# A four-layer graph network: a linear stage put six tiles behind its attention, half-row turns put inside a chunk of products, the next attention's second logits put into the stage before

**Trace summary.** One profiled execution on the slowest core, in us unless ns is written; L12 is line 12 of the kernel. 1 busy time (PEld: TensorE's weight loads), 2 busy tenths in 40 slices (PEclk: granted clock), 3 DMA queues, 4 the chain that ended last, 5 costly groups with the idle time before them and its releaser, 6 DMA issues. The chain is left out here.

```text
span 2530.6 us, 37828 instructions
## 1 busy us (share of the span) xinstructions
PE 2335.7 (92%) x14612; PEld 1551.3 (61%) x14612; DVE 1649.3 (65%) x3265; ACT 999.0 (39%) x1817; POOL 43.5 (2%) x90
## 2 busy tenths in 40 slices
PE   5799979999989999999879999978899899999998
PEld 2344436654445555555446599877555699996655
DVE  7876555335457777678787487665442579994377
ACT  1533352322123333334322266555221467773231
POOL 0000000000000000000000000000000000000000
PEclk8999989999999999999989999998999999999999
DMA  2111153111012223121320065334000256661031
GB/s 86 44 44 66 44 158 111 34 59 46 10 77 81 98 65 109 53 98 39 141 88 12 21 217 168 114 117 150 21 32 1 91 206 226 228 207 51 32 98 43
DMA packets 59924, 226.81 MB, mean 90 GB/s; under 512 B 7319, under 2 KB 9883, under 8 KB 59626
## 3 DMA queue, kind: packets, MB, share of 16 engines
q1 hardware_dynamic: 55258, 204.06, 23.5%
q0 software_dynamic: 4496, 20.40, 2.6%
HBM read 202.72 MB, written 21.72 MB: 89 GB/s over the span
## 5 line engine op out<-in xcount | busy, mean ns | idle before, releaser
L800 ACT ACTIVATE room_logit<-room_logit,room_peak 128x1280 f32<-128x1280 f32 x200 | 272.6, 1363 | 259.1 <-DVE room_peak L864 257.4
L745 PE MATMUL ps<-ident,room_logit 128*128 128x128 f32 x2000 | 268.5, 284 | 51.6 <-ACT room_logit L800 30.1
L864 DVE CUSTOM_DVE_ANT_0 room_logit<-room_logit,room_logc 128x1280 f32<-128x1280 f32 x186 | 276.2, 1485 | 9.3 <-DMA room_logc<-logc_d 0.2
L745 PEld LDWEIGHTS ps<-ident,room_logit 128*128 128x128 f32 x2000 | 231.9, 145 | 70.4 <-ACT room_logit L800 49.7
L854 DVE SCALAR_TENSOR_TENSOR room_logit<-room_s_row,room_d_most,room_s_row_fifth 128x1280 f32<-128x1280 f32 x134 | 207.1, 1546 | 4.1 <-ACT room_s_row_fifth L806 2.7
L765 PE MATMUL ps<-feat,t3a_pt_hi 128*128 128x128 f32 x1600 | 195.6, 278 | 0.1
L765 PEld LDWEIGHTS ps<-feat,t3a_pt_hi 128*128 128x128 f32 x1600 | 189.1, 195 | 0.5 <-issue 0.3
L767 PE MATMUL ps<-slots,t1a_pt_hi 128*128 128x512 f16 x400 | 152.3, 381 | 0.0
L768 PE MATMUL ps<-slots,t1a_pt_hi 128*128 128x512 f16 x400 | 152.1, 380 | 0.0
L769 PE MATMUL ps<-slots,t1a_pt_lo 128*128 128x512 f16 x400 | 152.1, 380 | 0.0
L765 PE MATMUL ps<-feat,t2a_pt_hi 128*128 128x192 f32 x800 | 139.3, 330 | 0.0
(11 more groups left out here) (367 smaller groups left out, 4908.4 us busy)
## 6 DMA issues: line engine op xcount, KB each, us to landing
room_logc<-logc_d SPq DMA_DIRECT2D x98, 640.0 KB, 4.0
room_logc<-bare_d SPq DMA_DIRECT2D x88, 640.0 KB, 4.0
slots<-in_L_gnn_W_dram SPq DMA_DIRECT2D x42, 256.0 KB, 3.0
room_s_row<-src_rows_d SPq DMA_DIRECT2D x14, 640.0 KB, 5.4
bare_d<-logs SPq DMA_DIRECT2D x10, 640.0 KB, 2.9
logc_d<-logs SPq DMA_DIRECT2D x10, 640.0 KB, 4.2
t2a_logc<-logc_d SPq DMA_DIRECT2D x10, 640.0 KB, 3.9
slots<-in_L_gnn_W_dram SPq DMA_DIRECT2D x12, 384.0 KB, 3.5
```

The source lines that it names most:

```text
L745: mm = pe.transpose(ps[:, k * P:(k + 1) * P], self.logit[:, u % 2, k * P:(k + 1) * P], ident[:])
L800: act.activation(self.logit[:, u % 2], self.logit[:, u % 2], ACT.Exp, bias=self.peak[:, u % 2:u % 2 + 1], scale=-1.0, accum_out=self.denom ...
L864: v.tensor_tensor_reduce(self.logit[:, u % 2], self.logit[:, u % 2], self.logc[slot], -1.0, -NO_EDGE / 10, ALU.add, ALU.min, self.peak[:, ...
```

**Old kernel.**

| what | us |
|---|---|
| time, median of 3 runs (lowest, highest) | 2531.54 (2529.97, 2532.86) |
| time of the profiled execution, and its span | 2532.46, 2530.6 |
| TensorE busy (share of the span) | 2335.7 (92%) |
| VectorE busy | 1649.3 (65%) |
| ScalarE busy | 999.0 (39%) |
| attention t1b runs, by its copies out of PSUM | 1245.6 to 1403.3 |
| t2a, t2b | 1459.1 to 1653.3, 1678.0 to 1893.8 |
| t3a, t3b | 1997.4 to 2365.9, 2412.7 to 2504.4 |

**Reference program.**

```python
h = (x @ W).reshape(n, heads, out_ch)
e = leaky_relu(a_src[src] + a_dst[dst], 0.2)
ex = jnp.exp(e - segment_max(e, dst)[dst])
alpha = ex / segment_sum(ex, dst)[dst]
out = segment_sum(alpha[:, :, None] * h[src], dst) + bias

x = _layernorm(x + layer1(x))     # L1: two attentions, t1a and t1b below
x = _layernorm(x + layer2(x))     # L2: norm, t2a, t2b, then a joined linear map Wu
x = _layernorm(x + layer3(x))     # L3: t3a, t3b
```

**Change tried.** In the stage of t1b the linear map follows six tiles behind (BEHIND = 6) and not two. Its weights come one block a round over six rounds, in two buffers and not three, and are loaded between the tiles of x, with tile 0 first. The root of the norm (`refine`) stays where it was, and the row is made (`affine`) later. In the stages of t2b and t3a the turn of the second half of a row moves from between two chunks of products into the middle of the second one. In five stages VectorE makes the next attention's logits of unit 1 (`scale_most`, `upper`) at the end of the stage, no longer at the start of the next; at the end of t2b's stage the same is done for `greatest` and `exps` of unit 1. The source rows of the next attention (`turn_rows`) are turned inside the last chunk of products in two stages.

```diff
             def pe_products(self, pe, n, chunks=None, between=None, at=None):
...
-                        if between and k == self.KT // 3:
+                        if between and k == (self.KT // 3 if at is None else at):
                             between()
...
# the end of t1a's stage, VectorE (the same in the stages of t1b, t2a, t2b, t3a)
                         nxt.greatest(v, 0)
                         low_row(U - 1)
+                        nxt.scale_most(v, EARLY, T, scores_of)
+                        nxt.upper(v, 1)
...
# the stage of t1b
-                lin = Projection(ctx, "l2a", banks, D, H2 * C2, 2 * H2, heads=H2, natural=3)
+                lin = Projection(ctx, "l2a", banks, D, H2 * C2, 2 * H2, heads=H2, natural=2)
+                BEHIND = lin.KT
+
+                def next_rows(pe):
+                    nxt.spread(pe, NG - 1, lin.scores_of)
+                    pe.wait_ge(att.acc_free, att.NC * T)
+                    pe.wait_ge(banks.x_taken, banks.x_uses)
+                    nxt.turn_rows(pe)
...
-                        for k in range(3):
-                            lin.sp_weights(sp, ins["L2_gnn_W1"], k)
+                        def row_and_weights(u):
+                            if u < T:
+                                sp.dma_start(x[:, u], x_spill[:, u]).then_inc(x_in[u], 16)
+                            if u < lin.KT:
+                                lin.sp_weights(sp, ins["L2_gnn_W1"], u)
+
+                        row_and_weights(0)
+                        row_and_weights(1)
                         att.load_more(sp)
-                        for i in range(T):
-                            sp.dma_start(x[:, i], x_spill[:, i]).then_inc(x_in[i], 16)
                         for u in range(T):
-                            for k in range(3 * u + 3, min(3 * u + 6, lin.KT)):
-                                lin.sp_weights(sp, ins["L2_gnn_W1"], k)
+                            row_and_weights(u + 2)
                             att.load_unit(sp, u)
...
# TensorE
-                        for u in range(T):
-                            if u:
+                        for u in range(T + BEHIND - 1):
+                            if 0 < u < T:
                                 att.turn(pe, u + 1)
                                 att.sums(pe, u)
-                            turn_row(u - 1, 0)
-                            products(u - 2)
-                            turn_row(u - 1, 1)
-                        products(T - 2)
-                        turn_row(T - 1, 0)
-                        turn_row(T - 1, 1)
+                            turn_row(u - BEHIND + 1, 0)
+                            products(u - BEHIND)
+                            turn_row(u - BEHIND + 1, 1)
...
-                        lin.pe_products(pe, T - 1, [1], between=lambda: nxt.spread(pe, NG - 1, lin.scores_of))
-                        pe.wait_ge(att.acc_free, att.NC * T)
-                        pe.wait_ge(banks.x_taken, banks.x_uses)
-                        nxt.turn_rows(pe)
+                        lin.pe_products(pe, T - 1, [1], between=lambda: next_rows(pe))
...
# VectorE (ScalarE's list changes in the same way)
-                        att.scale_most(v, EARLY, T, None)
-                        att.upper(v, 1)
                         att.low(v, 0)
                         att.greatest(v, 1)
-                        for u in range(T):
+                        for u in range(T + BEHIND - 1):
                             att.low(v, u + 1)
-                            bias_row(u)
+                            if u < T:
+                                bias_row(u)
                             att.upper(v, u + 2)
                             att.greatest(v, u + 2)
-                            affine(u - 1)
-                            for k in range(3 * u, min(3 * u + 3, lin.KT)):
-                                lin.v_weights(v, k)
-                            if 3 * u + 3 == lin.KT:
+                            refine(u - 1)
+                            if u < lin.KT:
+                                lin.v_weights(v, u)
+                            if u == lin.KT - 1:
                                 lin.v_score_weights(v)
-                            split(u - 1, 0)
-                            chain(u)
-                            split(u - 1, 1)
-                        affine(T - 1)
-                        split(T - 1, 0)
-                        split(T - 1, 1)
+                            affine(u - BEHIND + 1)
+                            split(u - BEHIND + 1, 0)
+                            if u < T:
+                                chain(u)
+                            split(u - BEHIND + 1, 1)
...
# the stage of t2b, TensorE
                             products(n - 4, 0)
-                            turn_join(n - 1, 1)
-                            products(n - 4, 1)
+                            if 0 <= n - 4 < T:
+                                lin.pe_products(pe, n - 4, [1], between=lambda: turn_join(n - 1, 1), at=lin.KT // 2)
+                            else:
+                                turn_join(n - 1, 1)
...
# its end, ScalarE and VectorE
+                        nxt.keep_rows(act)
                         nxt.exps(act, 0)
                         out(T - 1, 1)
-                        nxt.keep_rows(act)
+                        nxt.exps(act, 1)
                         out(T - 1, 2)
...
                         nxt.greatest(v, 0)
+                        nxt.scale_most(v, EARLY, T, lin.scores_of)
+                        nxt.upper(v, 1)
+                        nxt.greatest(v, 1)
...
# the stage of t3a, TensorE
                             products(n - 2, 0)
-                            turn_row(n - 1, 1)
-                            products(n - 2, 1)
+                            if 0 <= n - 2 < T:
+                                lin.pe_products(pe, n - 2, [1], between=lambda: turn_row(n - 1, 1), at=lin.KT // 2)
+                            else:
+                                turn_row(n - 1, 1)
```

More of the change, by code:

```diff
@@ L851, in upper @@
                     v.wait_ge(self.d_scaled, 2)
+                    if self.after:
+                        v.wait_ge(self.after.turned, NG * self.after.U)
                 if u >= 2:
@@ L1209, in scores_of, with pe_products @@
                 return self.scored, tiles
-            def pe_products(self, pe, n, chunks=None, between=None):
+            def pe_products(self, pe, n, chunks=None, between=None, at=None):
                 for c in range(self.NC) if chunks is None else chunks:
@@ L2121, in normed_attention_then_gat_in @@
                 rows_in, scaled, staged = sem("g5_rows_in"), sem("g5_scaled"), sem("g5_staged")
+                BEHIND = lin.KT
+                assert 2 <= BEHIND < T
+                def next_rows(pe):
[3 more added lines that the diff above has]
+                    nxt.turn_rows(pe)
                 with nc.Block() as block:
@@ L2191, in _ @@
                         att.exps(act, 1)
-                        for u in range(T):
+                        for u in range(T + BEHIND - 1):
                             att.highs(act, u + 1)
-                            for k in range(3 * u, min(3 * u + 3, lin.KT)):
-                                lin.act_weights(act, k)
+                            if u < lin.KT:
+                                lin.act_weights(act, u)
                             att.exps(act, u + 2)
[L2197 to L2205, removed]
+                            take_row(u - BEHIND + 1, 0)
+                            out(u - BEHIND, 0)
+                            if u < T:
+                                norm.guess(act, u)
+                            out(u - BEHIND, 1)
+                            take_row(u - BEHIND + 1, 1)
                         nxt.fifth(act, 0)
@@ L2218, in chain @@
                         def chain(n):
-                            if n < 0:
-                                return
                             att.invert(v, n)
@@ L2224, in chain, with refine @@
                             norm.take_stats(v, n)
+                        def refine(n):
+                            if 0 <= n < T:
+                                norm.refine(v, n)
                         def affine(n):
-                            if n < 0:
+                            if not 0 <= n < T:
                                 return
-                            norm.refine(v, n)
                             if n == 0:
@@ L2431, in gat_then_joined_then_gat_in, with next_rows @@
                 assert join.KT == len(JOIN_AT)
+                def next_rows(pe):
+                    nxt.spread(pe, NG - 1, lin.scores_of)
+                    pe.wait_ge(att.acc_free, U)
+                    pe.wait_ge(banks.x_taken, banks.x_uses)
+                    nxt.turn_rows(pe)
                 def join_now(s):
@@ L2691, in _ @@
                             products(n - 2, 0)
-                            turn_row(n - 1, 1)
```

(12 more changed lines are left out.)

**Forecast.** TensorE, busy for 92% of the span, was taken to set the end. Gains of 5 us net (t1b's stage), 9 (t2b's), about 5 (t3a's) and some 3 (earlier logits) sum to 22 us: 2509 us, range 2498 to 2521.

**After the run.** Run time stayed within half a per cent, down by 0.36%.

The changed kernel takes 2522.78 us (median of 6 runs, 2521.56 to 2525.67) against 2532.45 us of the kernel before beside it: a ratio of 0.9964, 95% interval 0.9951 to 0.9977. The forecast was 2509 us, in a range of 2498 to 2521 us. The profiled execution took 2522.79 us and has a span of 2520.9 us, 9.7 us less than the span before.

What follows compares the result with a forecast made beforehand.

Steps and rivals of the forecast that it cites:

- the new lag of six tiles: Stage of t1b: about 20 us of waits and clock gained, much of it lost again, net gain 5 us.
- The step that failed: Five rounds after the attention in t1b's stage: nothing covers the second half's split, 1.44 us each time, 6 us more.
- half-clock time: Start of t1b's stage: matmuls at half clock after the three waits give some 3 us more gain.
- Rounds one to six: Stage of t1b: VectorE needs 12.3 us a round, some 17 with the first row, TensorE 11.0; about 8 us of waits.
- the way to a slower end: VectorE falls behind in rounds one to six by 25 us or more, turned halves only move waits: about 2540 us.
- The start of the stage: Stage of t1b: waits of 11.2 and 6.3 us nearly go, the 4.9 us wait loses about 1 us.
- The turned halves: Turn inside a chunk meets a finished split: 9 of 20.2 us go in t2b's stage, about 5 of 6.9 in t3a's.
- The earlier logits: Logits made at a stage's end take some 3 us from the 30.1 us of waits for an exponential.
- The forecast loss of 1 us: Border before t1b: unit 1's logits at the end of t1a's stage hold it up by about 1 us.

**Why the time fell by less than half of the forecast.**

**Main cause.** The change forecast at 22 us of gain gave 9.7 us because the new lag of six tiles, which was to give 5 us, cost 17.7 us (17.5 us by the ratios to the kernels before that ran beside them). With the old lag put back and everything else changed, the kernel took 2505.07 us and not 2522.78 us. Nearly all of this cost is made in the five rounds that are left of the linear map when the attention is over (a round is one tile of the attention or, after it, of the linear map): with VectorE's list alone changed there, so that it makes the next row ahead of the split of this row's second half, the kernel took 2506.23 us, and these rounds took 41.4 us and not 58.4 us. The lag of six tiles is then about even, and not the gain of 5 us that was forecast; the rest is missed in the first six rounds, below.

**The step that failed.** The prediction said that five rounds are left after the attention, "with nothing to cover the split of a second half, which costs 1.44 us each time": 6 us (five times 1.44 us would be 7.2 us; the difference does not matter here). The wait for the split was sized rightly: it is 1.29 us a round once the row is made first, 6.5 us in five rounds. What the step left out is the order of VectorE's list. There the making of the next row stands behind that split, so its two steps, 1.04 and 1.08 us, came after it on the way to TensorE, although the row needed only results that had been ready for long. In the one such round of the kernel before, TensorE waited 1.20 us for the split and then had products to do from 1436.71 us until it turned the last row at 1442.63 us, without a wait for that row. In the changed kernel TensorE's list asks for the next row first, ahead of these products. So each gap was 3.18 us (the first 3.97 us), 16.7 us in the five rounds. The Trainium skill, page "PSUM — Partial Sum Buffer", section "Engine vs sequencer instructions", says that the queues of ScalarE, VectorE and GpSimd are strictly first in, first out. The trace agrees: VectorE was idle for 7.43 us with the row's two steps next behind the split, and began them 0.35 us after the split began.

**The clock, left out for these rounds.** The prediction gave half-clock time back at the start of the stage and took none away at its end. Here are windows of the changed kernel in each of the five rounds after the attention, from about the end of the gap (start and end, length, busy time of PE, PEld, DVE, ACT and POOL, granted clock, share and rate of DMA):

```profile
1410.00:1414.00 4.00, 4.00 (x20) 2.92 (x19) 0.89 (x2) 0.60 (x1) 0.00 (x0) 0.50 0.02 4
...
1422.00:1425.00 3.00, 2.92 (x14) 2.24 (x15) 1.31 (x3) 0.60 (x1) 0.00 (x0) 0.50 0.00 0
...
1433.40:1437.00 3.60, 3.56 (x27) 2.74 (x28) 1.27 (x2) 1.05 (x3) 0.00 (x0) 1.00 0.00 0
1443.40:1447.00 3.60, 3.59 (x27) 2.74 (x28) 1.24 (x2) 1.05 (x3) 0.00 (x0) 1.00 0.02 5
1453.30:1457.00 3.70, 3.62 (x17) 2.75 (x18) 1.31 (x3) 0.60 (x1) 0.00 (x0) 0.50 0.00 0
```

After three of the five gaps the clock is at 0.50 (1.2 GHz) for some us. A round with it takes 12.4 us (1409.66 to 1422.09) or 11.4 us, a round without it 10.0 us, all by the starts of the turns:

```profile
1433.44 0.66 PE L1171 MATMUL ps<-ident,n_stage 128*128 128x128 f32 x4 [3.18 <-DVE n_stage L2246]
...
1443.41 0.66 PE L1171 MATMUL ps<-ident,n_stage 128*128 128x128 f32 x4 [3.18 <-DVE n_stage L2246]
```

TensorE's busy time in the five rounds is 41.43 us, against 34.65 us for the same matmuls when the gaps are 1.29 us: 6.8 us went to the clock, and 10.2 us to longer waits, together 17.0 us. Forecast were 6 us for these rounds; their waits and the clock took 16.97 + 6.8 = 23.8 us.

**Rounds one to six: the right mechanism, sized too small.** These are the rounds of the attention in which VectorE takes in a weight block each, up to the first row. Forecast were about 8 us of waits, since VectorE with a weight block needs 12.3 us a round and TensorE 11.0 us. Measured are 7.8 us in five waits for the accumulator, and then 4.8 and 1.5 us for the first row: 14.1 us. The round is 13.3 us long, not 12.3 us. ScalarE's timeline in the changed kernel shows the rest:

```profile
1291.95 0.20 ACT L1300 ACTIVATE n_root<-n_var 128x2 f32<-128x2 f32 x1 [5.24 <-DVE n_var L1295]
1292.19 0.20 ACT L1302 ACTIVATE n_root<-n_root 128x2 f32<-128x2 f32 x1
1292.30 1.34 ACT L816 ACTIVATE t1b_pt_hi<-ps 128x512 f16<-128x512 f32 x3
```

and VectorE's:

```profile
1292.91 0.69 DVE L875 TENSOR_TENSOR t1b_pt_lo<-ps,t1b_pt_hi 128x512 f16<-128x512 f32 x1 [0.99 <-ACT t1b_pt_hi L816]
```

ScalarE waits 5.24 us for the variance that VectorE makes last in its round, and only then copies the next unit out of PSUM, for which VectorE in turn stands idle for 0.99 us. Two lists in fixed order wait for one another once a round, and the estimate of 12.3 us missed this 0.99 us; that it would go with another order is argued here and was not run.

The wait for the first row, which ended at 1331.33 us, cost clock as well:

```profile
1330.00:1336.00 6.00, 3.16 (x14) 2.80 (x15) 4.64 (x9) 0.60 (x1) 0.00 (x0) 0.50 0.00 0
```

From 1331.3 to 1339.6 us TensorE was busy for 6.76 us at a granted clock of 0.50. At the full clock this would be about half, so by this estimate some 3.4 us more were lost, which the forecast did not have. The 25 us that the forecast named as the way to a slower end were not reached in these rounds.

**The start of the stage: right.** The 11.2 us for the first row and the 6.3 us for the accumulator went from the start of the stage, and the 4.9 us wait lost 1.0 us, as forecast. The 3 us of clock came too: behind these waits TensorE was busy at half clock for 2.39, 4.02 and 2.48 us in the kernel before, and for about 3 us, behind the one wait left, in the changed kernel. By the estimate above, half of the difference is 3 us; the first row's wait lost as much again.

**The turned halves: right, and somewhat too small.** Forecast were 9 and 5 us, 14 us together. Made alone on the kernel before, this part took 19.3 us off, and the waits for a split fell by 12.1 us (20.2 to 8.1) in the one stage and by 5.4 us (6.9 to 1.5) in the other.

**The earlier logits: not shown.** Forecast were 3 us off the waits for an exponential. Without the one wait at the start of t1b, which the lag sets, these were 25.2 us before (30.1 - 4.9) and 22.2 us in the changed kernel (26.1 - 3.9), but 23.9 us with the old lag put back (30.1 - 6.2), 25.3 us with the row made first (29.2 - 3.9), and 24.1 us when the half row was besides turned inside the products (28.0 - 3.9): no steady gain. The borders between stages show small effects. In the kernel before:

```profile
PE ps L745 <- PEq L54: 13.8, 4, 4.8
...
PE ps L745 <- PEq L1879: 5.7, 1, 5.7
```

The first of these lines, TensorE's first turns behind four borders, is 11.8 us in the changed kernel and with the old lag put back, and still 13.8 us with the turned halves alone: 2.0 us that belong to the rest of the change, the earlier logits and the turned source rows; no run tells the two apart. The second is the border before t1b. The forecast loss of 1 us is there: this wait is 6.9 us and was 5.7 us.

**What to carry to other kernels.**

When a lag is made longer, write down the drain, the rounds that are left when the leading work is over, as a timeline of its own. Here these rounds had none of the attention's work that hid the hand-over between engines, and VectorE's list order, harmless in the full rounds, was then on the path. In such rounds put work whose inputs are ready ahead of the work that waits for another engine; the same instructions in another order were worth 16.6 us here (2522.78 to 2506.23 us; 14.7 us by the ratios to the kernels before that ran beside them). Turning the second half of a row inside a chunk of products, so that TensorE has matmuls to issue while the other engines copy, took off 19.3 us in two stages, and with the row made first another 7.7 us in the drain (2506.23 to 2498.57 us).

**What the runs showed of the hardware.**

Gaps of the same length did not have the same effect: of four gaps of 3.18 us between like rounds, TensorE was granted 0.50 after two and 1.00 after the other two. After gaps of 1.29 us it stayed at 1.00 through all five rounds. Shorter gaps differ as well: in the attention's rounds, three gaps of 1.96 us in the changed kernel were followed by 1.00, and one of 1.96 us in the kernel with the row made first (it ended at 1292.98 us) by 0.50: from 1294.9 to 1297.0 us the granted clock was 0.50.
